# A Mamba block with a routed feed-forward on one core: new order and banks behind the last scan, a reordered head, diagonal matrices built in the head

## What was changed

- `HEAD`: on TensorE the projection `zx2` goes behind `wx`, and the matmul pair `first_ld` is cut in two, the first half waiting only for the first half of `xc`. On VectorE `first_norm` goes ahead of the second `a_stats`, and `first_dx` is cut in two with `first_coef` between. `diags`, the five diagonal matrices for `skip` and `mix`, moves from unit 3 of chunk 0 to a place ahead of `first_dx`.
- `LAST` and `TAIL`: `hm_1@5`, `hm_2@5` (GpSimd) and `w2a@5`, `w2b@5` (TensorE) move from the last chunk's units to the part behind them. `c2_gb@4` moves there too, and `c2_gb@5` and it are done by VectorE. `y14` and `y15` stand first on TensorE, and the order of all engines and the banks in that part are new.
- The banks of the side stages are named by a table, where they were dealt out in turn, and a mask's bank is free once ScalarE has copied it (`c2_msb`), where it was free after GpSimd's product (`c2_hm`).

```diff
--- before.py
+++ after.py
@@ -305,46 +305,56 @@
...
         HEAD = {
-            "pe": """a_tr@0 out_and_x zx0a@0 zx0b@0 zx1a@0 zx1b@0 zx2@0 first_ld wx@0 first_b:0 first_b:1 zx3@0 a_tr@1""",
-            "act": """winT:0 first_norm a_xT@0 a_norm@1 first_silu:0 first_silu:1 dt_act@0 decays:0 hi@0 decays:1 mid@0 silu_z@0
+            "pe": """a_tr@0 out_and_x zx0a@0 zx0b@0 zx1a@0 zx1b@0 first_ld:0 first_ld:1 wx@0 zx2@0 first_b:0 first_b:1 zx3@0 a_tr@1""",
+            "act": """first_norm winT:0 a_xT@0 a_norm@1 first_silu:0 first_silu:1 dt_act@0 decays:0 hi@0 decays:1 mid@0 silu_z@0
                 a_xT@1""",
-            "dve": """a_stats@0 taps a_stats@1 first_norm winT:1 winT:2 x_copies negated sel out_copy first_dx first_coef""",
+            "dve": """a_stats@0 taps first_norm a_stats@1 winT:1 winT:2 x_copies negated sel out_copy diags first_dx:0 first_coef
+                first_dx:1""",
             "pool": "a_rstd@0 a_rstd@1 rem1@0 S@0",
...
             "pe": ["mix@5", "w1_2@4", "c2_o1@5 c2_ohT@4", "c1_wout@6", "mask_0@4 c2_score@5", "mask_1@4 mask_2@4", "w1_0@5",
-                   "w1_1@5 c2_ohT@5", "w1_2@5", "w2a@4", "w2b@4", "c1_tr@6 mask_0@5", "mask_1@5 mask_2@5", "skip@7", "w2a@5",
-                   "w2b@5"],
+                   "w1_1@5 c2_ohT@5", "w1_2@5", "w2a@4", "w2b@4", "c1_tr@6 mask_0@5", "mask_1@5 mask_2@5", "skip@7", "",
+                   ""],
             "act": ["w1_1@4", "c2_xm@5", "w1_2@4", "c2_ohT@4 c2_n4@3 c2_tanh@5", "", "mask_0@4", "mask_1@4 mask_2@4",
...
             "pool": ["", "c2_grs@3", "", "", "c2_out@3", "c1_rs@6 hm_0@4", "hm_1@4", "c1_x1@6", "hm_2@4", "c1_xrs@6", "", "",
-                     "c2_rs@4 hm_0@5 hm_1@5", "hm_2@5", "c2_gb@4", ""],
+                     "c2_rs@4 hm_0@5", "", "", ""],
             "sync": ["", "c_load3@7", "", "c_load4@7", "c2_out@3", "c_load5@7", "", "c_load6@7", "", "c_load7@7", "", "",
...
         TAIL = {
-            "pe": """mix:0 o1:0 w22:0 y14 score:0 y15 w01:0 wout:0 wout:1 ohT:0 m01:0 m2:0 w2:0 tr:0 tr:1 mix:1 mix:2
-                mix:3 o1:1 o1:2 o1:3 score:1 w22:1 w01:1 ohT:1 w01:2 w01:3 m2:1 m01:1 score:2 score:3 w2:1 ohT:2
-                ohT:3 w22:2 m01:2 w22:3 m2:2 m2:3 m01:3 w2:2 w2:3""".split(),
-            "act": """xm:0 tanh:0 h2:0 c2_n3@5 h01:0 c2_n4@4 ohTc:0 n1:0 n1:1 xf:0 xf:1 xfT:0 xfT:1 c2_n4@5 n3:0 xm:1 xm:2
-                xm:3 tanh:1 tanh:2 tanh:3 h2:1 n4:0 h01:1 ohTc:1 h01:2 h01:3 ohTc:2 ohTc:3 h2:2 h2:3 n3:1 n4:1 n3:2
-                n3:3 n4:2 n4:3""".split(),
-            "dve": """c2_zstats@5 c2_gstats@4 gate:0 gate:1 oh:0 rr:0 rr:1 hm2:0 x1:0 hm01:0 x1:1 c2_gstats@5 z:0 g:0 oh:1
-                out:0 hm2:1 hm01:1 oh:2 oh:3 z:1 hm01:2 hm2:2 hm2:3 hm01:3 g:1 z:2 z:3 out:1 g:2 g:3 out:2 out:3""".split(),
-            "pool": """c2_rs@5 c2_grs@4 r1:0 c2_out@4 r1:1 c2_gb@5 r2:0 r2:1 c2_grs@5 r3:0 c2_out@5 r4:0 r3:1 r4:1 r3:2
-                r3:3 r4:2 r4:3""".split(),
+            "pe": """y14 y15 mix:0 wout:0 wout:1 o1:0 w01:0 score:0 w22:0 w2a@5 w2b@5 ohT:0 m01:0 m2:0 tr:0 w2:0 mix:1
+                tr:1 o1:1 w01:1 score:1 mix:2 mix:3 ohT:1 w22:1 m01:1 m2:1 o1:2 o1:3 score:2 score:3
+                w2:1 ohT:2 w22:2 w22:3 m2:2 m01:2 ohT:3 w01:2 w01:3 m2:3 m01:3 w2:2 w2:3""".split(),
+            "act": """xm:0 c2_n4@4 tanh:0 h01:0 n1:0 n1:1 h2:0 ohTc:0 xf:0 xfT:0 xf:1 xm:1 xfT:1 tanh:1 c2_n3@5 h01:1 xm:2
+                ohTc:1 h2:1 xm:3 tanh:2 tanh:3 c2_n4@5 n3:0 ohTc:2 h2:2 h2:3 ohTc:3 h01:2 h01:3 n3:1
+                n4:0 n4:1 n3:2 n3:3 n4:2 n4:3""".split(),
+            "dve": """c2_gb@4 c2_gstats@4 gate:0 gate:1 rr:0 rr:1 oh:0 x1:0 x1:1 hm01:0 hm2:0 c2_zstats@5 oh:1 c2_gb@5
+                c2_gstats@5 z:0 hm2:1 hm01:1 oh:2 oh:3 z:1 hm2:2 g:0 hm2:3 hm01:2 hm01:3 g:1 z:2 z:3
+                out:0 out:1 g:2 g:3 out:2 out:3""".split(),
+            "pool": """hm_1@5 hm_2@5 c2_grs@4 c2_out@4 r1:0 r1:1 r2:0 r2:1 c2_rs@5 c2_grs@5 r3:0 c2_out@5 r3:1 r4:0 r4:1
+                r3:2 r3:3 r4:2 r4:3""".split(),
             "sync": "c2_out@4 c2_out@5 store:0 store:1 store:2 store:3".split(),
...
         TAIL_BANK = {
-            "mix": (0, 1, 0, 2), "o1": (0, 0, 1, 2), "w22": (1, 1, 2, 1), "score": (0, 0, 1, 0),
-            "w01": (1, 3, 1, 2), "wout": (2, 3), "ohT": (0, 0, 0, 1), "m01": (0, 3, 0, 0), "m2": (1, 0, 2, 3),
-            "w2": (0, 3, 1, 0), "tr": (1, 0),
+            "mix": (0, 2, 3, 2),
+            "wout": (1, 0),
+            "o1": (2, 2, 5, 2),
+            "w01": (3, 0, 5, 0),
+            "score": (1, 2, 3, 1),
+            "w22": (2, 3, 3, 1),
+            "ohT": (1, 0, 2, 3),
+            "m01": (1, 0, 4, 2),
+            "m2": (2, 4, 2, 1),
+            "tr": (3, 0),
+            "w2": (1, 0, 0, 1),
         }
@@ -353,9 +363,8 @@
...

-        IN_W = ("a_tr zx0a zx1a zx2 zx3 wx ld c1_wout c1_tr mix c2_o1 c2_score c2_ohT w1_0 w1_1 w1_2 mask_0 mask_1 mask_2"
-                " w2a").split()
-        W_BANK_OF = {name: i % W_BANKS for i, name in enumerate(p for row in PLAN["pe"] for p in row if p in IN_W)}
+        W_BANK_OF = dict(w1_2=0, zx0a=2, zx1a=1, c2_ohT=0, c1_wout=2, mask_0=0, zx2=1, zx3=2, mask_1=0, a_tr=1, mask_2=2,
+                         wx=0, w2a=0, ld=1, c1_tr=2, mix=2, c2_o1=1, w1_0=2, c2_score=1, w1_1=2)

@@ -994,11 +1003,10 @@
...

-            def first_dx():
+            def first_dx(i):
                 wait(dve, "a_silu", 0)
-                for i in range(HALVES):
-                    wait(dve, "a_dt", 0, i + 1)
-                    nc.vector.tensor_tensor(dx[:, 0, i, :], dt[:, 0, i, :], xc[:, 0, i, :], ALU.mult).then_inc(s["a_dx"], 1)
+                wait(dve, "a_dt", 0, i + 1)
+                nc.vector.tensor_tensor(dx[:, 0, i, :], dt[:, 0, i, :], xc[:, 0, i, :], ALU.mult).then_inc(s["a_dx"], 1)

@@ -1093,9 +1101,6 @@
...
                     return
-
-                if n == 0 and u == 3:
-                    diags()
                 b = b_ps[u % B_BANKS]
@@ -1115,10 +1120,18 @@
...

+            def c2_gb(n, par):
+                wait(dve, "c2_n3", n)
+                wait(dve, "c2_out", n - 1)
+                tiles_ = lambda v: v[:, :].unsqueeze(1).broadcast_to([128, NT, DM])
+                nc.vector.tensor_tensor(g1[:, :, :], n3[:, :, :], tiles_(gam), ALU.mult).then_inc(s["c2_gb"], 1)
+                wait(dve, "c2_gb", n, 1)
+                nc.vector.tensor_tensor(g2[:, :, :], g1[:, :, :], tiles_(bet), ALU.add).then_inc(s["c2_gb"], 1)
+
             pieces = {"a_stats": a_stats, "gate": gate,
...
                       "c2_oh": c2_oh,
-                      "c2_zstats": c2_zstats, "c2_gstats": c2_gstats}
+                      "c2_zstats": c2_zstats, "c2_gb": c2_gb, "c2_gstats": c2_gstats}

@@ -1241,7 +1254,7 @@
...
                                           "negated": negated, "sel": sel_copies, "out_copy": out_copy,
-                                          "first_dx": first_dx, "first_coef": first_coef}, {"gate": t_gate, "rr": t_rr, "x1": t_x1, "oh": t_oh, "hm01": t_hm01, "hm2": t_hm2,
+                                          "diags": diags, "first_dx": first_dx, "first_coef": first_coef}, {"gate": t_gate, "rr": t_rr, "x1": t_x1, "oh": t_oh, "hm01": t_hm01, "hm2": t_hm2,
                                           "z": t_z, "g": t_g, "out": t_out})
@@ -1259,8 +1272,10 @@
...
                 bank = W_BANK_OF[piece_]
-                if bank in freed:
+                if bank in freed and len(freed[bank]) == 3:
                     wait(pe, *freed[bank])
+                elif bank in freed:
+                    twait(pe, *freed[bank])
                 freed[bank] = (name, n, k)
@@ -1284,13 +1299,16 @@
...

-            def first_ld():
-                wait(pe, "a_silu", 0)
-                pe.wait_ge(s["wx_copied"], 1)
-                pe.wait_ge(s["wT_copied1"], WIN_BANKS - 1)
-                for i in range(HALVES):
-                    last = nc.tensor.matmul(bu_ps[:, :], wldT[:, i, :], xc[:, 0, i, :], start=(i == 0), stop=(i == HALVES - 1))
-                last.then_inc(s["a_ld"], 1)
+            def first_ld(i):
+                if i == 0:
+                    pe.wait_ge(s["wx_copied"], 1)
+                    pe.wait_ge(s["wT_copied1"], WIN_BANKS - 1)
+                    wait(pe, "a_zxc", 0)
+                else:
+                    wait(pe, "a_silu", 0)
+                last = nc.tensor.matmul(bu_ps[:, :], wldT[:, i, :], xc[:, 0, i, :], start=(i == 0), stop=(i == HALVES - 1))
+                if i == HALVES - 1:
+                    last.then_inc(s["a_ld"], 1)

@@ -1407,7 +1425,7 @@
...
                     wait(pe, "c2_ohT", n)
-                    take(f"mask_{j}", "c2_hm", n, j + 1)
+                    take(f"mask_{j}", "c2_msb", n, j + 1)
                     nc.tensor.matmul(W[f"mask_{j}"][0:GR, :], spread9[:, j, :, :].rearrange("p a b -> p (a b)"), ohT[:, :],
```

## The computation

```python
# x: (4, 1024, 128); d_inner 256, 16 states, 4 taps; 9 paths of width 32
def attn(x):                                    # a selective scan (Mamba)
    xn = x * rsqrt(mean(x * x) + 1e-6) * g
    x_s, z = split(xn @ W_in.T)
    xc = silu(causal_conv(x_s, conv_w) + conv_b)
    params = xc @ W_x.T                         # B (16), C (16), log_dt (1)
    dt = softplus(log_dt @ W_dt.T + b_dt)
    for t in range(1024):                       # h: (256, 16) per batch
        h = exp(dt * A) * h + dt * B * xc
        y = sum_over_states(h * C)
    return x + ((y + xc * D) * silu(z)) @ W_out.T

def ffn(x):                                     # routed: one of nine paths per token
    xm = mk[0] * x[t - 1] + mk[1] * x[t] + mk[2] * x[t + 1]
    h = xm @ W1[p] + b1[p];  paths = h @ W2[p] + b2[p]
    one_hot = onehot(argmax(tanh(xm @ Wo1 + bo1) @ Wo2 + bo2))
    return layernorm(x + sum_p(paths * one_hot)) * gamma + beta

x = x + layernorm(attn(layernorm(x)))
x = x + layernorm(ffn(layernorm(x)))
```

## The kernel as it stood

| what | value |
|---|---|
| time, median of 3 runs | 600.09 us (599.9 to 600.93) |
| the profiled execution: its time, its span | 603.05 us, 601.3 us |
| VectorE busy | 552.4 us (92%) |
| TensorE busy | 500.0 us (83%) |
| GpSimd busy | 474.3 us (79%) |
| ScalarE busy | 369.3 us (61%) |
| GpSimd `hm` product (99x512), mean of 18 | 1,265 ns |
| GpSimd `prod` product (128x1024), mean of 128 | 2,357 ns |

### One profiled run, no edit

One profiled execution on the slowest core, in us unless ns is written; L12 is line 12 of the kernel. 1 busy time (PEld: TensorE's weight loads), 2 busy tenths in 40 slices (PEclk: granted clock), 3 DMA queues, 4 the chain that ended last, 5 costly groups with the idle time before them and its releaser, 6 DMA issues. The chain is left out here.

```text
span 601.3 us, 6454 instructions
## 1 busy us (share of the span) xinstructions
PE 500.0 (83%) x1541; PEld 239.7 (40%) x1541; DVE 552.4 (92%) x1028; ACT 369.3 (61%) x635; POOL 474.3 (79%) x450
## 2 busy tenths in 40 slices
PE   4887779767886899799988998899989994987693
PEld 2333324323342344254434444434434341444562
DVE  5399999999999999999999999999999999885646
ACT  3775863676458645966596857784696563533452
POOL 5058886798689968799889999899799978685713
PEclk9979999999999999989998999999999999899585
DMA  4051231223212221113022322222211213000100
GB/s 95 17 195 71 73 105 71 70 72 102 74 71 73 96 78 71 38 71 105 36 88 72 106 71 87 68 80 84 81 45 70 88 41 117 1 0 1 36 9 28
DMA packets 27589, 41.43 MB, mean 69 GB/s; under 512 B 5718, under 2 KB 19232, under 8 KB 27552
## 3 DMA queue, kind: packets, MB, share of 16 engines
q1 hardware_dynamic: 26752, 40.75, 20.5%
q10 hardware_dynamic: 800, 0.27, 0.2%
HBM read 38.65 MB, written 2.36 MB: 68 GB/s over the span
## 5 line engine op out<-in xcount | busy, mean ns | idle before, releaser
L645 POOL TENSOR_TENSOR prod<-h,csb 128x1024 f32<-128x1024 f32 x128 | 301.4, 2357 | 53.0 <-issue 29.1
L1449 PE MATMUL y_ps<-prod,ident 128*128 128x512 f32 x512 | 243.3, 599 | 1.8 <-DVE yg L1041 1.5
L837 ACT ACTIVATE decay<-dt,nega 128x512 f32<-128x512 f32 x256 | 167.2, 711 | 13.2 <-DVE h L1115 12.9
L1449 PEld LDWEIGHTS y_ps<-prod,ident 128*128 128x128 f32 x512 | 98.7, 194 | 84.1 <-issue 77.7
L1107 DVE TENSOR_TENSOR bu_ps<-b_ps,dx 128x512 f32<-128x512 f32 x128 | 86.5, 676 | 3.1 <-PE b_ps L1440 1.9
L1107 DVE TENSOR_TENSOR b_ps<-b_ps,dx 128x512 f32<-128x512 f32 x128 | 88.1, 688 | 0.0
L1440 PE MATMUL b_ps<-S,sel 99*128 99x512 bf16 x126 | 49.7, 395 | 39.0 <-DVE h L1115 38.9
L1115 DVE TENSOR_TENSOR_SCAN h<-decay,carry,bu_ps 128x512 f32<-128x512 f32 x64 | 81.3, 1271 | 0.0
L1115 DVE TENSOR_TENSOR_SCAN h<-decay,carry,b_ps 128x512 f32<-128x512 f32 x64 | 80.3, 1255 | 0.0
L1115 DVE TENSOR_TENSOR_SCAN h<-decay,bu_ps 128x512 f32<-128x512 f32 x64 | 77.5, 1210 | 0.1
L1115 DVE TENSOR_TENSOR_SCAN h<-decay,b_ps 128x512 f32<-128x512 f32 x64 | 76.4, 1194 | 0.0
(11 more groups left out here) (201 smaller groups left out, 685.0 us busy)
## 6 DMA issues: line engine op xcount, KB each, us to landing
csb<-c_rows SPq DMA_DIRECT2D x64, 512.0 KB, 3.7
xa<-in_L_attn_x_dram SPq DMA_DIRECT2D x8, 256.0 KB, 5.1
xres<-in_L_attn_x_dram SPq DMA_DIRECT2D x8, 256.0 KB, 4.8
out_dram<-ob SPq DMA_DIRECT2D x6, 256.0 KB, 2.5
out_dram<-ob SPq DMA_DIRECT2D x4, 128.0 KB, 1.8
win_n<-in_L_attn_W_in_dram ACTq DMA_DIRECT2D x1, 256.0 KB, 4.2
c_rows<-coef SPq DMA_DIRECT2D x8, 32.0 KB, 1.6
w<-in_L_ffn_W_dram SPq DMA_DIRECT2D x3, 48.0 KB
```

Source lines behind the costliest of these rows:

```text
L645: last = nc.gpsimd.tensor_tensor(prod[:, u % RING, :, :], h[:, u % RING, :, :], cbc, ALU.mult)
L837: nc.scalar.activation(decay[:, place, i, :], dt[:, par, i, :], ACT.Exp, scale=nega[:, i, u:u + 1]).then_inc(s["decay_ready"], 1)
L1449: last = nc.tensor.matmul(y_ps[i][:, :], ident[:, :], prod[:, u % RING, i, :], start=(u == 0), stop=(u == NS - 1))
```

## Forecast, written ahead of the run

VectorE bounds the chunks, a ScalarE, TensorE and VectorE chain the head, and GpSimd, TensorE, then chunk 7's chain the part behind the last scan. 600.1 - 4.3 (head with diagonal matrices) - 8 (behind the scan) = 587.8 us, range 581 to 594.

## Timing with the edit

New time over old: 0.9741, so faster.

| | before | after |
|---|---|---|
| time, median of 4 runs | 600.0 us (599.43 to 600.93) | 584.48 us (583.85 to 585.32) |
| ratio | | 0.9741, 95% interval 0.9723 to 0.9759 |
| profiled execution: time, span | 603.05, 601.3 us | 584.79, 583.0 us |
| mean granted TensorE clock | 0.955 | 0.974 |

The kernel became 15.5 us faster.

The account below looks back on a forecast made before the run.

Parts of the forecast that it names:

- The diagonal matrices: Moved from VectorE's full stretch, where all five take 3.1 us, into 8.95 us of idle time in the head: about 3 us less.
- The head: Ahead of the first scan: cutting the matmul pair and copying the coefficients ahead of the second `dx` gives about 1.3 us more.
- its two terms: In the head: ScalarE's 0.78 us wait for the matmul pair now cut, and the second `dx` of 0.65 us.
- The bank table: Banks of the stages in the 8 chunks: no gain counted in the sum; waits from it only in the slower case.
- the slower rival: A new-bank-table stage waits in each of 8 chunks, TensorE 2 us late, 16 us over all: 603.5 us; slower had chance 0.03.
- The gate 8 us earlier after the scan: Behind the last scan: the last `prod` starts at 538.5, not 542.63, and the gate near 543, not 550.95.
- The end moves by the same 8 us: Behind the last scan: second `mix` comes 8 us earlier, TensorE then has the same work, so the end gains 8 us.
- TensorE at half clock behind `mix:1`: At the end: TensorE full from 566 to 578, then at half clock, taken as not changed by the new order.

## Afterwards

### Why the prediction was right, and where it was not

The prediction was 587.8 us, within 581 to 594; measured were 584.48 us. The main cause of the gain is the new order and the new banks behind the last scan: with the old tables of that part (the old tail) put back into the new kernel, the time was 593.5 us, so that they are worth 9.0 of the 15.5 us and all the rest 6.8 us against the kernel before (15.8 us in sum, since the kernel before stood at 600.33 us beside that run and at 600.0 us beside the kernel after). The forecast had 8 us for this part and 4.3 us for the rest. Of the 3.3 us that it missed by, the bank table, put at nothing, is 2.0.

Two marks are used below. The gate is VectorE's product with the finished sum of chunk 7's scan, the first step of chunk 7 behind that scan. `mix:1` is TensorE's matmuls for the second half of chunk 6, which need the first transpose of chunk 7 and from which TensorE works with little pause.

**The diagonal matrices (forecast 3 us): right.** Moved alone they shortened chunk 0 by 3.12 us in the trace, and the time by 4.4 us by the medians and 3.6 us by the ratio (2.4 to 4.8). Their last three operations took 0.67 us in the head and 2.77 us beside GpSimd's `prod`. In the full change 0.9 us was given back in the same chunk: with the new head VectorE waited 1.01 us for a decay of unit 2, which the sum did not have.

**The head (forecast 1.3 us): its two terms right, one part left out.** The forecast counted 0.78 us for the matmul pair and 0.65 us for the second `dx`. From ScalarE's second `xc`, which comes ahead of both, to VectorE's first product it took 5.53 us with the new head, and 6.75 to 7.16 us in three traces of the old one, so 1.2 to 1.6 us less. The product itself came at 25.19 us and not at 27.98, 2.8 us earlier, but that mark lies between 26.90 and 29.28 in the three traces of the old head and between 24.43 and 25.35 in seven of the new one, so a single pair can be off by 1 us and more. The part left out is `first_norm`, which goes ahead of the second `a_stats` on VectorE and ahead of the copy `winT:0` on ScalarE: `xr` began at 8.97 and not at 10.35, and the second `xc` at 19.66 and not at 20.82. That it is the cause of the rest was not tested by itself. By the start of chunk 1 the head and the diagonal matrices together were worth 4.98 us, where the forecast had 4.3.

**The bank table (forecast nothing, and the slower rival): wrong in sign.** The rival had a stage of the new table wait in each chunk, 16 us over all; its sum of 603.5 us is 0.3 us short of 587.8 and 16. The chunks 1 to 6 took the same time within 0.01 us in both traces. In the last chunk the new table and the earlier release took a wait away: before, TensorE waited 5.09 us for a bank that GpSimd's `hm` freed, and VectorE 1.93 us for TensorE. With the old tail tables kept and only the table and the release new in that chunk, it was 2.0 us shorter than before, and 2.9 us shorter than with the diagonal matrices alone. VectorE's row of slices before shows it: 8 and not 9 in the thirty-fifth slice, 511 to 526 us, in which the wait falls. The text ahead of the prediction gave that slice as 90% or more.

**The gate 8 us earlier after the scan: nearly right.** With the old tail the gate came 13.2 us behind the last scan, with the new one 5.5 us, 7.7 us earlier; against the trace of the kernel before it is 7.0 us. The forecast named two causes, GpSimd's 5 us of work ahead of the last `prod` and TensorE's side work ahead of the last sums, and did not divide the 8 us between them. GpSimd's work, put back ahead of the last `prod`, made the gate 3.5 us later. With the sums and `wout` first on TensorE and GpSimd's work left in place, the gate came 5.6 us earlier. The two overlap, so they do not add up to 7.7.

**"The end moves by the same 8 us": the number came out, the step did not hold as it was said.** An earlier gate is not enough. With only that new front in the old order the time fell by 2.3 us for a gate 5.6 us earlier, since chunk 7's first norm stood 3.7 us behind older norms in ScalarE's queue. Freed of that, and with the first transpose at once behind it, the time was 592.1 us and still no better: `mix:1` stood behind the second transpose, which waited 4.4 us for a bank, in part because that run had put an older norm later.

With the new order and banks in all queues, and GpSimd's work still ahead of the last `prod`, the time was 585.7 us, 5.6 us less than with the front alone, though the gate came 1.5 us later than there. Moving GpSimd's work as well gave the last 1.2 us, which is not clear of the noise: the gate comes 3.5 us earlier, but the part behind `mix:1` takes 1.5 us longer. So of the 9.0 us some 2.3 are those of the front alone, 5.6 those of the remaining order and banks, and 1.2 those of GpSimd's work. In this new order the gate does set the end: with 3.4 us of unread matmuls ahead of it the kernel took 588.5 us, 4.1 us more by the medians (2.8 us by the ratios). In the old order GpSimd's products for older chunks also held up two small VectorE operations of chunk 7 ahead of `mix:1`, which took 0.94 and 1.24 us in the trace of the kernel before and 0.17 us each in that of the kernel after; what this was worth was not tested. Each of the half orders took away one wait and met the next. Which single one of the remaining moves is worth most was not separated.

**TensorE at half clock behind `mix:1` (forecast: as before): the rows were not typical.** The granted clocks of 0.80 and 0.50 read ahead of the result were those of one execution, 3 us slower than the median. From `mix:1` to the end that execution was granted 0.64 and took 35.6 us; three other traces with the old order there show 0.82, and 31.6 to 31.8 us; the kernel after shows 0.86 and 33.0 us. Matmuls put into the old order's longest wait in the tail raised the granted clock from the gate to `mix:1` to 0.98, from 0.75 in a trace without them, and left the time at 600.4 us. So the clock explains some 4 us of the difference between the two traces, and none that was found of the difference between the medians.

In the traces the sum behind the last scan, against the new kernel with the old tail, is: gate 7.7 us earlier, gate to `mix:1` 1.8 us shorter (14.8 and 13.0), the rest 1.3 us longer (it has chunk 5's norms and products in it now), 8.1 us in all, beside 9.0 us by the medians. The forecast had `mix:1` 8 us earlier and nothing given back behind it; it came 9.5 us earlier, and 1.3 were given back. That the 8 us came out so near is in part that these two misses cancel.

### What to carry to other kernels

Where engines work in fixed orders, move what is ahead of a chain's start on every engine, and then follow the chain to the next queue in which it stands ready and waits; here an earlier start of 5.6 us was worth 2.3 us until the other such places were cleared too. Place the owners of a PSUM bank in the same look: a new bank table, with a mask's bank freed by ScalarE's copy and not by a later product, took away a wait of 2 us that stood in the row of slices only as an 8 among nines. Before a clock is read as a cost of an order, or a mark in the head as its gain, look at a second execution of it.

### What the runs showed of the hardware

Two kinds of VectorE operation with all operands in SBUF ended only some 0.5 us behind the end of GpSimd's `prod` when they met it. Three `tensor_scalar` of 128x128 took 2.77 us beside a `prod` of 2.44 us and 0.67 us with GpSimd idle. The second product of `c2_gb@4`, 128x512, took 2.72 us beside the last `prod` and 0.69 us for chunk 5, with GpSimd idle; `prod` itself took 2.65 us there, 2.36 us as a rule. The scans and the products with an operand in PSUM ran beside `prod` at their usual 1.2 and 0.68 us, and so did the first statistics behind unit 3 of chunk 0, which read one operand from SBUF: 0.84 us beside a `prod`, 0.87 us with GpSimd idle. By the Trainium skill, page "SBUF — State Buffer", section "SBUF: two separate sides", VectorE and GpSimd share a port pair that one instruction holds to its end, and a VectorE operation asks for it in a 2-port mode, or with two SBUF inputs against a GpSimd operation that reads SBUF; these rows agree. Behind the gate the same held for much smaller operations. In the kernel before:

```profile
556.14 0.94 DVE L1138 TENSOR_SCALAR tnm<-tmv 128x2 f32<-128x2 f32 x1
...
558.65 1.24 DVE L1138 TENSOR_SCALAR tnm<-tmv 128x2 f32<-128x2 f32 x1
```

These two `tensor_scalar` of 128x2, which stand in chunk 7's chain, met GpSimd products of 128x512 that ran from 555.80 to 557.06 and from 558.61 to 559.87, and ended with them; all twelve of their kind took 0.17 us in the kernel after. In the kernel after the gate itself was not held up by its `prod`: the statistics behind the 2.72 us were done at 536.16, and the gate began at 536.97.

In four traces with the same order from `mix:1` to the end, the granted clock over that stretch was 0.64 once and 0.82 three times, and it took 35.6 us once and 31.6 to 31.8 us three times.
